# Four layers of a graph network in one kernel: elu in place in PSUM, batch-norm sums as matmuls with a column of ones

## The edit

In h1 and h2 the positive part of elu is written to `psB0` instead of an SBUF tile; the sum of the parts, the product with w0 and the scan then read it there, the first two in place. In h0, h1 and h2 the two VectorE additions for each unit are gone. Instead TensorE multiplies a column of ones by `outr` and by its squares, two matmuls of 512 columns each for a unit, and adds up in two rows of `psB1` over the hop; this step stands first in TensorE's body, for the unit before that of `product`. At the end of a hop VectorE copies the two rows out, and TensorE makes columns of them.

```diff
@@ -156,11 +156,11 @@
 PLAN = {
     ("weight", "stats"): {
         "src_weights": (1, 1), "out_rows": (3, 2), "product": (3, 3), "slots": (0, 4), "store": (3, 5),
-        "slot_gather": (0, 7), "total": (2, 8), "squares": (3, 9), "nsrc_root": (0, 10), "sums": (3, 11),
+        "slot_gather": (0, 7), "total": (2, 8), "squares": (3, 9), "nsrc_root": (0, 10), "sums": (4, 2),
         "load": (0, 12), "turn": (2, 13), "weigh": (1, 14),
     },
     ("bn_elu", "stats"): {
-        "elu_message": (1, 1), "sums": (3, 2), "product": (3, 3), "out_rows": (3, 4), "elu_parts": (1, 5),
+        "elu_message": (1, 1), "sums": (4, 2), "product": (3, 3), "out_rows": (3, 4), "elu_parts": (1, 5),
         "gather": (1, 7), "store": (3, 8), "squares": (3, 9), "total": (1, 10), "turn": (1, 11), "load": (1, 12),
     },
     ("ln_bn", "bias"): {
@@ -834,7 +834,7 @@
         n_x3T = wide_sb("n_x3T")
         n_hT = [wide_sb("n_hT0"), wide_sb("n_hT1")]
         n_u3 = wide_sb("n_u3")
-        z_sum, sq_sum = n_hT
+        sum_rows = sb("sum_rows", [1, 2, GE])
         n_out = wide_sb("n_out")
         got8 = [sb(f"got8_{p}", [P, UT, 2], I32) for p in range(2)]
         deg8 = sb("deg8", [P, UT])
@@ -1102,7 +1102,21 @@
                                              start=(c == 0), stop=(c == 1))
                     last.then_inc(Q("turned"), 1)
 
-                return {"product": product, "turn": turn, "self_turn": self_turn,
+                def column_sums(u):
+
+                    nt = tiles_in(u)
+                    n = nt * P // GE
+                    last = isinstance(u.no, int) and u.no == NU - 1
+                    for k, x, signal in ((0, outr[u.parity], "out_ready"), (1, sq, "squared")):
+                        pe.wait_ge(Q(signal), u.done)
+                        for b in range(n):
+                            ins = pe.matmul(psB1[0:1, k * GE:(k + 1) * GE], ones_col[:, :],
+                                            flat(x)[:, b * GE:(b + 1) * GE],
+                                            start=first(u.no) and b == 0, stop=last and b == n - 1,
+                                            skip_group_check=True)
+                    ins.then_inc(Q("sums"), 1)
+
+                return {"product": product, "turn": turn, "sums": column_sums, "self_turn": self_turn,
                         "self_product": self_product, "hidden": sage_hidden, "message": sage_message,
                         "sage_turn": sage_turn}
 
@@ -1149,9 +1163,9 @@
 
                     nt = tiles_in(u)
                     act.wait_ge(Q("raw_used"), u.done)
-                    need(act, Q("message"), u.done - 1)
+                    need(act, Q("summed"), u.done - 1)
                     y = self.psT[:, 0:nt * P]
-                    act.activation(flat(n_u1, nt), y, ACT.Relu, bias=bn_c[:, :], scale=bn_a[:, :])
+                    act.activation(psB0[:, 0:nt * P], y, ACT.Relu, bias=bn_c[:, :], scale=bn_a[:, :])
                     act.activation(flat(n_u2, nt), y, ACT.Relu, bias=bn_nc[:, :], scale=bn_na[:, :]
                                    ).then_inc(Q("elu_in"), 1)
                     act.wait_ge(Q("elu_in"), u.done)
@@ -1268,11 +1282,12 @@
                     nt, p = tiles_in(u), u.parity
                     dve.wait_ge(Q("exp_done"), u.done)
                     need(dve, Q("summed"), u.done - 1)
-                    dve.scalar_tensor_tensor(flat(n_u0, nt), flat(n_u3, nt), -1.0, flat(n_u1, nt), ALU.add, ALU.add
+                    elu = psB0[:, 0:nt * P]
+                    dve.scalar_tensor_tensor(elu, flat(n_u3, nt), -1.0, elu, ALU.add, ALU.add
                                              ).then_inc(Q("elu_done"), 1)
                     dve.wait_ge(Q("elu_done"), u.done)
                     dve.wait_ge(Q("w0_in", p), u.half * 16 + 16)
-                    dve.tensor_tensor(flat(n_u0, nt), flat(n_u0, nt), flat((n_x3, n_x3b)[p], nt), ALU.mult
+                    dve.tensor_tensor(elu, elu, flat((n_x3, n_x3b)[p], nt), ALU.mult
                                       ).then_inc(Q("message"), 1)
 
                 def total(u):
@@ -1280,7 +1295,7 @@
                     nt, p = tiles_in(u), u.parity
                     if front == "bn_elu":
                         dve.wait_ge(Q("message"), u.done)
-                        src = flat(n_u0, nt)
+                        src = psB0[:, 0:nt * P]
                     else:
                         dve.wait_ge(Q("turned"), u.done)
                         src = self.psT[:, 0:nt * P]
@@ -1289,15 +1304,6 @@
                     start = 0.0 if first(u.no) else agg[1 - p][:, UT - 1, P - 1:P]
                     dve.tensor_tensor_scan(flat(agg[p], nt), same[:, bass.ds(u.no * UE, nt * P)], src, start,
                                            ALU.mult, ALU.add).then_inc(Q("summed"), 1)
-
-                def sums(u):
-
-                    nt = tiles_in(u)
-                    dve.wait_ge(Q("squared"), u.done)
-                    need(dve, Q("sums"), u.done - 1)
-                    for to, x in ((z_sum, outr[u.parity]), (sq_sum, sq)):
-                        last = dve.tensor_tensor(to[:, 0:nt, :], to[:, 0:nt, :], x[:, 0:nt, :], ALU.add)
-                    last.then_inc(Q("sums"), 1)
 
                 def biased(u):
                     nt, p = tiles_in(u), u.parity
@@ -1334,7 +1340,7 @@
                     dve.tensor_tensor(sq2[:, 0:nt, :], sq2[:, 0:nt, :], over(row["L2_gnn_gamma"], nt), ALU.mult
                                       ).then_inc(Q("normed"), 1)
 
                         "total": total, "before_norm": before_norm,
                         "scale_h": lambda u: norm_h.scale(dve, Q, u, tiles_in(u))}
 
@@ -1801,11 +1807,11 @@
                     for part in plan:
                         run(pe, part[2], streams(part, lambda x: x.pe_steps(pe)))
                     if last_hop is not None and last_hop.post == "stats":
-                        pe.wait_ge(last_hop.Q("sums"), NU)
-                        for ps, x in ((psB0, z_sum), (psB1, sq_sum)):
-                            for j in range(UT):
-                                last = pe.matmul(ps[:, 0:1], x[:, j, :], ones_col[:, :],
-                                                 start=(j == 0), stop=(j == UT - 1))
+                        pe.wait_ge(last_hop.Q("totals"), 1)
+                        for k in range(2):
+                            for j in range(GT):
+                                last = pe.matmul(psA[:, k * GE:k * GE + 1], sum_rows[:, k, j * P:(j + 1) * P],
+                                                 ones_col[0:1, :], start=(j == 0), stop=(j == GT - 1))
                         last.then_inc(last_hop.Q("stats_done"), 1)
 
                 @block.scalar
@@ -1815,10 +1821,6 @@
 
                 @block.vector
                 def _(dve):
-                    if last_hop is not None and last_hop.post == "stats":
-                        dve.memset(z_sum[:, :, :], 0.0)
-                        dve.memset(sq_sum[:, :, :], 0.0).then_inc(last_hop.Q("sums_clear"), 1)
-                        dve.wait_ge(last_hop.Q("sums_clear"), 1)
                     for part in plan:
                         run(dve, part[2], streams(part, lambda x: x.dve_steps(dve)))
                     if last_hop is not None and last_hop.post == "stats":
@@ -1832,9 +1834,13 @@
 
         def bn_finish(dve, Q):
 
+            dve.wait_ge(Q("sums"), NU)
+            for k in range(2):
+                last = dve.tensor_copy(sum_rows[:, k, :], psB1[0:1, k * GE:(k + 1) * GE])
+            last.then_inc(Q("totals"), 1)
             dve.wait_ge(Q("stats_done"), 1)
-            dve.tensor_scalar(bn_t[:, 0:1], psB0[:, 0:1], 1.0 / N, None, ALU.mult)
-            dve.tensor_scalar(bn_t[:, 1:2], psB1[:, 0:1], 1.0 / N, None, ALU.mult
+            dve.tensor_scalar(bn_t[:, 0:1], psA[:, 0:1], 1.0 / N, None, ALU.mult)
+            dve.tensor_scalar(bn_t[:, 1:2], psA[:, GE:GE + 1], 1.0 / N, None, ALU.mult
                               ).then_inc(Q("moments"), 1)
             dve.wait_ge(Q("moments"), 1)
             dve.tensor_tensor(bn_t[:, 2:3], bn_t[:, 0:1], bn_t[:, 0:1], ALU.mult).then_inc(Q("moments"), 1)
```

More of the change, by code:

```diff
@@ L1335, in affine @@
                                       ).then_inc(Q("normed"), 1)
-                return {"scale_x": scale_x, "slots": slots, "src_weights": src_weights, "affine": affine, "sums": sums, "biased": biased, "elu_message": elu_message,
+                return {"scale_x": scale_x, "slots": slots, "src_weights": src_weights, "affine": affine, "biased": biased, "elu_message": elu_message,
                         "total": total, "before_norm": before_norm,
```

## The program it belongs to

```python
def _graph_conv(x, src, dst, ew, W, b, norm_src, norm_dst):
    h = x * norm_src[:, None]
    msg = h[src] * ew[:, None]
    agg = jax.ops.segment_sum(msg, dst, num_segments=N)
    out = agg @ W
    return out * norm_dst[:, None] + b

def _batch_norm(h, gamma, beta):
    mean = jnp.mean(h, axis=0)
    var = jnp.mean(jnp.square(h - mean), axis=0)
    return gamma * (h - mean) * jax.lax.rsqrt(var + EPS) + beta

h = _graph_conv(x, edge_src, edge_dst, edge_weight, W1, b1, ns, nd)
h = jax.nn.elu(_batch_norm(h, gamma, beta))
h = _graph_conv(h, edge_src, edge_dst, edge_weight, W2, b2, ns, nd)
h = jax.nn.elu(_batch_norm(h, gamma, beta))
h = _graph_conv(h, edge_src, edge_dst, edge_weight, W3, b3, ns, nd)
h = _batch_norm(h, gamma, beta)
...
x = _layernorm(x + L0_gnn(x, ...))     # then blocks L1, L2 and L3 in the same way
```

## Baseline

| | |
|---|---|
| median of three runs | 4971.87 us |
| profiled execution | 4952.51 us (span 4950.7 us) |
| busy over the span: TensorE, VectorE, ScalarE, GpSimd | 3471.8, 3604.9, 2516.1, 3034.8 us |
| h1, from its first to its last elu sum | 774 to 1058 us, granted TensorE clock 0.62 |
| h2, the same | 1090 to 1394 us, granted TensorE clock 0.62 |
| h0, a steady part of it | 540 to 680 us, granted TensorE clock 0.66 |

### One profiled run, no edit

The page is one execution under the profiler, slowest core; times in us unless marked ns, Lnnn a source line. Parts: engine busy times, 40 slices in busy tenths (PEclk is TensorE's granted clock), DMA queues, the critical chain, the costliest instruction groups (busy, mean ns, idle before and its releaser), DMA issues. The chain is left out here.

```text
span 4950.7 us, 65888 instructions
## 1 busy us (share of the span) xinstructions
PE 3471.8 (70%) x18160; PEld 2559.8 (52%) x18160; DVE 3604.9 (73%) x6675; ACT 2516.1 (51%) x5632; POOL 3034.8 (61%) x2734
## 2 busy tenths in 40 slices
PE   0884543444436778888888887777889999758875
PEld 0331443333335556766665666655665666535654
DVE  7885454545559988997887879998985444559884
ACT  0000553545534457886776775456874444425554
POOL 0772757758756546665776767887765444116665
PEclk9997665656667789998888988888999999969997
DMA  3330333434434444553443443335653333135552
GB/s 123 103 103 21 102 95 109 127 98 128 127 122 162 159 152 154 179 169 114 137 137 118 132 135 99 111 110 172 218 187 117 109 107 105 58 120 176 176 174 80
DMA packets 238505, 634.34 MB, mean 128 GB/s; under 512 B 60749, under 2 KB 91306, under 8 KB 237409
## 3 DMA queue, kind: packets, MB, share of 16 engines
q1 hardware_dynamic: 152920, 477.53, 27.4%
q0 software_dynamic: 81536, 152.95, 11.3%
q10 hardware_dynamic: 3856, 1.64, 0.1%
HBM read 374.85 MB, written 258.59 MB: 128 GB/s over the span
## 5 line engine op out<-in xcount | busy, mean ns | idle before, releaser
L963 POOL DMA_INDIRECT raw<-tab_z,slot_idx x588 | 675.6, 1149 | 286.0 <-issue 173.3
L850 DVE BATCH_NORM_STATS2 n_st<-n_u 128x6 f32<-128x256 f32 x1960 | 693.2, 418 | 66.5 <-POOL n_u L1462 51.3
L963 POOL DMA_INDIRECT raw<-tab_g,slot_idx x588 | 577.3, 982 | 196.6 <-issue 180.4
L1462 POOL TENSOR_TENSOR n_u<-n_xin,c_row 128x1024 f32<-128x1024 f32 x98 | 232.4, 2371 | 501.6 <-PE wide L909 401.5
L915 PE MATMUL wide<-w_L_gnn_W,agg 128*128 128x128 f32 x2352 | 403.0, 342 | 160.7 <-DVE agg L1290 153.7
L915 PEld LDWEIGHTS wide<-w_L_gnn_W,agg 128*128 128x128 f32 x2352 | 388.6, 256 | 205.2 <-DVE agg L1290 153.9
L1556 PEld LDWEIGHTS wide<-ws,n_hT 128*128 128x128 f32 x3136 | 441.2, 229 | 81.2 <-issue 81.2
L1545 PE MATMUL wide<-n_x3T,ws 128*128 128x512 f32 x784 | 430.4, 681 | 63.2 <-ACT n_x3T L1603 43.7
L963 POOL DMA_INDIRECT raw<-tab_a,slot_idx x392 | 394.1, 1005 | 115.6 <-issue 113.3
L1290 DVE TENSOR_TENSOR_SCAN agg<-same,agg,wide 128x1024 f32<-128x1024 f32 (+1 forms) x192 | 440.7, 2295 | 30.4 <-PE wide L1101 17.7
L1556 PE MATMUL wide<-ws,n_hT 128*128 128x128 f32 x3136 | 459.9, 316 | 0.0
(11 more groups left out here) (256 smaller groups left out, 8466.2 us busy)
## 6 DMA issues: line engine op xcount, KB each, us to landing
xinh<-xs_x SPq DMA_DIRECT2D x120, 512.0 KB, 5.2
n_xin<-in_x_dram SPq DMA_DIRECT2D x98, 512.0 KB
out_dram<-n_out SPq DMA_DIRECT2D x98, 512.0 KB
tab_z<-outr SPq DMA_DIRECT2D x72, 512.0 KB
xs_x<-xnew SPq DMA_DIRECT2D x72, 512.0 KB, 4.7
tab_a<-outr SPq DMA_DIRECT2D x72, 512.0 KB, 2.8
tab_g<-outr SPq DMA_DIRECT2D x72, 512.0 KB, 3.0
xinh<-tab_a SPq DMA_DIRECT2D x48, 512.0 KB, 3.8
```

What stands on the lines that cost most here:

```text
L850: return dve.bn_stats(st[:, pair, :], src[:, j:j + 2, :].rearrange("p t f -> p f t"))
L963: pool.indirect_dma_start(out=raw[p][:, j, :], out_offset=None, in_=self.table, in_offset=bass.IndirectOffsetOnAxis(ap=column(self.idx, u. ...
L1462: pool.tensor_tensor(n_u0[:, :, :], n_xin[:, :, :], over(c3_row), ALU.add).then_inc(Q("u0_ready"), 1)
```

## Timing with the edit

The kernel now needs 1.4% less time.

The changed kernel takes 4901.27 us (median of four runs, 4891.71 to 4903.57) against 4971.34 us before (four runs, 4961.94 to 4976.08). The ratio is 0.9861, with a 95% interval of 0.9842 to 0.988. The profiled execution took 4891.71 us.

The account below looks back on a forecast made before the run. GpSimd was taken to bound h1 and h2 at 12.0 us a unit; gains of 50 to 75 us there and 5 to 10 us in h0 were to lead to 4895 us, range 4845 to 4955 us.

Parts of the forecast that it names:

- the first step of the forecast: In h1 and h2, VectorE's elu steps, scan and additions stretch GpSimd's gathers; the change removes the cause of 106.5 us excess.
- The new loop: In h1 and h2, ScalarE and TensorE form a loop: 10.1 us at full clock, 13.7 us at half; 10.5 to 11 expected.
- ScalarE's part: Scaled rows, elu parts and squares on ScalarE, before the sums' second half can run, in h1 and h2: 6.4 us.
- their price at 1.2 GHz: On TensorE, 1024 columns of sums and 1024 of product: 3.65 us each at 1.2 GHz, half at 2.4 GHz.
- a mostly full clock: The sums more than double TensorE's streamed columns, so its clock was expected mostly full, a unit taking 10.5 to 11 us.
- The danger named: TensorE's clock stays at 1.2 GHz: over 12 us in h0, loop 13.7 us in h1/h2, kernel about 5100 us; slower: 0.10.
- the forecast's own terms: Gains of 50 to 75 us over 50 units of h1 and h2, and 5 to 10 us in h0.
- the term for h1 and h2: A unit falls from GpSimd's 12.0 us to 10.5 to 11 us; 50 units give back 50 to 75 us.

## Review

### Why the prediction was right

**The main cause.** The elu steps and the scan no longer stretch GpSimd's gathers, because one input of each now lies in PSUM. That was the first step of the forecast, with 106.5 us of excess over 392 gathers in h1 and h2. Beside a time of 4960.84 us for the kernel before, the kernel with only elu, its product and the scan moved to PSUM took 4891.24 us, as large a gain as the whole change (4901.27 us against 4971.34 us), and the excess fell to 24.2 us. With only the sums moved to TensorE it took 4954.39 us, no gain that can be measured, and 89.4 us of excess stayed. With the whole change but the scan's input back in SBUF the excess was 62.5 us and the kernel took 4921.68 us. The mechanism shows in single rows: a gather that began 0.52 us into a scan with two inputs in SBUF took 2.58 us and ended 0.75 us after the scan did, while one that began 0.56 us into a scan that reads PSUM took 0.94 us. It also shows in all of them: before, 138 of the 392 gathers took over 1 us, and each had begun inside a VectorE instruction with two inputs in SBUF; after, none took over 0.96 us. The Trainium skill's page "SBUF — State Buffer" says, in "SBUF: two separate sides", that VectorE and GpSimd share a pair of ports under an exclusive lock: a VectorE instruction with two SBUF inputs that starts first has it for its whole length against a GpSimd instruction that reads SBUF, which then waits. The trace agrees on the waiting: the gathers of h1 and h2 took 1217 ns in the mean before and 944 ns after. That reading SBUF is the condition on GpSimd's side, no run here shows.

**The new loop.** The forecast said that not all of the 106.5 us would come back, since rows, elu parts, squares, sums and product form a loop over ScalarE and TensorE, in practice of 10.5 to 11 us, against the 12.0 us that GpSimd had needed for a unit. The loop measured 10.59 us. ScalarE's part came out as summed, at 6.4 us; the sums of the squares (1.88 us) and the product (2.05 us) were each a little longer than half their price at 1.2 GHz, and 0.3 us went for handing over. That this loop is what holds the kernel was shown by opening it: with the column sums moved behind the turn the kernel took 4843.86 us.

**The clock.** The forecast expected a mostly full clock. The granted clock in h1 and h2 rose from 0.61 to 0.91. It was a condition of the forecast and not a source of gain: with only elu, its product and the scan in PSUM it was 0.57 and the time as good. The danger named, a loop of 13.7 us at 1.2 GHz and about 5100 us, did not come about.

**The sum.** The forecast gave 50 to 75 us for h1 and h2 and 5 to 10 us for h0. Measured from first gather to first gather, the two hops went from 663.6 to 604.2 us, 59.4 us. h0 gave 6 us, as its 196 gathers went from 192.2 to 184.9 us. The time was forecast at 4895 us and came out at 4901.27 us; 4895 us takes off 77 us, where the middle of the forecast's own terms is 70 us, which is what was measured. That the term for h1 and h2 held is in part luck. From first to last gather the two hops became 88.6 us shorter, more than the 75 us at the upper end, and 29.3 us of that were lost behind the last gathers, where the forecast had no term.

**What it did not see.** It counted the additions among the things whose removal pays, without a price of their own. In the trace before, 40 of the 138 long gathers ended behind an addition, with 40.8 of the 106.5 us. But gathers that escape the additions fall into the elu steps and the scan: with the additions alone gone, 89.4 us remained and no gain could be measured. Where elu is in PSUM, taking them away paid nothing either as the change does it. With the additions left on VectorE, h1 and h2 took 590.1 us; with the sums on TensorE ahead of the product, 604.2 us. It paid only with the sums behind the turn: 4843.86 us against 4891.24 us. Nor did the forecast see how the gain is held back: GpSimd finished issuing h1 42.7 us sooner, and 14.9 us of that were lost behind the last gather, where the idle time grew from 30.9 to 45.8 us. With the sums behind the turn it was 29.95 us, so it is the loop that lengthens this wait.

### What to carry to other kernels

Where GpSimd issues gathers back to back, read their length one by one beside VectorE's rows: if the long ones end just after VectorE instructions with two SBUF inputs, put one of those inputs in PSUM, and take the longest instruction first. Do not add up what each instruction costs: here the additions held 40.8 us of the excess, and removing them alone took off 17. When work moves to another engine, write down the new loop in the order of each engine's program before counting the gain; a step that waits for the end of another engine's chain belongs behind the steps that others wait for (4901.27 us with the sums ahead of the product, 4843.86 us behind the turn). An engine that runs ahead of such a loop gives part of its gain back at the end of each stage.

### What the runs showed of the hardware that was not expected

Whether a gather is stretched depends on when it begins. In the trace before, 179 of 392 began while a VectorE instruction with two SBUF inputs ran; 138 of these took over 1 us and ended 0.74 to 0.84 us after that instruction, and the other 41 had begun in its first 0.07 us or its last 0.19 us. Writing to SBUF does not do it: with the product's output moved back to SBUF and one of its inputs still in PSUM, a gather that began 0.65 us into it took 0.95 us. Working in place in PSUM cost VectorE next to nothing: the elu sum took 1.23 us for 128x1024 before (median 1226 ns) and after (1229 ns), and the scan 2.35 us from either memory. The forecast had priced a float32 matmul against a single column of ones like one against a full square of weights, and that is nearly so: at a granted clock of 0.97 (800 to 990 us after the change), two matmuls of 512 columns against ones took 1.88 us, and the product, eight matmuls of 128 columns, 2.05 us.
